# Local attention: the order of two ScalarE copies and of the residual additions on VectorE

## The diff under test

Two orders change; no operation is added or taken away. On ScalarE the first mixing copy stands ahead of the copy of projection 6 (`nxt(6)`), and the second ahead of `probs_hi_again(s, 1, 0)` and of the copy of projection 7. On VectorE both halves of the residual addition stand ahead of the first mixing subtraction; before, one stood behind the first, the other behind the third.

```diff
@@ ScalarE, step
                 probs_hi_again(s, 0, 1)
                 probs_hi(s, 1, first)
+                mixed_hi(s, 0, first)
                 nxt(6)
-                mixed_hi(s, 0, first)
+                mixed_hi(s, 1, first)
                 probs_hi_again(s, 1, 0)
                 nxt(7)
-                mixed_hi(s, 1, first)
                 probs_hi_again(s, 1, 1)
                 for j in range(2, JOBS):
                     mixed_hi(s, j, first)
@@ VectorE, step
                 probs_lo(s, 0)
-                mixed_lo(s, 0)
                 if behind:
                     residual(unit - 1, 0, first=isinstance(unit, int) and unit == 1)
+                    residual(unit - 1, 1, first=False)
+                mixed_lo(s, 0)
                 mixed_lo(s, 1)
                 probs_lo(s, 1)
                 for j in range(2, JOBS):
                     mixed_lo(s, j)
-                    if behind and j == 2:
-                        residual(unit - 1, 1, first=False)
                     if behind and j in (3, 4):
                         moments(unit - 1, j - 3)
```

## The computation

```python
q = (hidden_states @ Wq).reshape(bsz, q_len, NUM_HEADS, HEAD_DIM).transpose(0, 2, 1, 3)
k = (hidden_states @ Wk).reshape(bsz, q_len, NUM_HEADS, HEAD_DIM).transpose(0, 2, 1, 3)
v = (hidden_states @ Wv).reshape(bsz, q_len, NUM_HEADS, HEAD_DIM).transpose(0, 2, 1, 3)
scores = jnp.einsum('bhqd,bhkd->bhqk', q, k) * SCALING + mask
attn = jax.nn.softmax(scores.astype(jnp.float32), axis=-1).astype(q.dtype)
out = jnp.einsum('bhqk,bhkd->bhqd', attn, v)
out = out.transpose(0, 2, 1, 3).reshape(bsz, q_len, NUM_HEADS * HEAD_DIM)
return out @ Wo
...
x = _layernorm(x + _L0_attn_ref(x, L0_attn_Wq, L0_attn_Wk, L0_attn_Wv, L0_attn_Wo), axis=-1)
x = _layernorm(x + _L0_xattn_ref(...), axis=-1)
x = _layernorm(x + _L0_ffn_ref(...), axis=-1)
```

## Baseline

| what | value |
|---|---|
| time, median of 3 runs | 1700.36 us (1698.76 to 1703.14) |
| the profiled execution's own time | 1698.33 us |
| its span | 1696.6 us |
| PE (matmul) busy | 1530.4 us (90%) |
| DVE busy | 1002.0 us (59%) |
| ACT busy | 834.8 us (49%) |
| mean granted TensorE clock | 0.923 |
| L358 PE, first matmul of a mixing job, idle before it | 16.3 us, of which 16.0 behind DVE a_mix_lo L615 |
| L494 ACT, `mixed_hi` | 152.4 us in 256, 595 ns each |
| L615 DVE, `mixed_lo` | 175.3 us in 256, 690 ns each |
| L466 ACT, `copy_qk` | 152.8 us in 256, 597 ns each |

### Its profile

The page is one execution under the profiler, slowest core; times in us unless marked ns, Lnnn a source line. Parts: engine busy times, 40 slices in busy tenths (PEclk is TensorE's granted clock), DMA queues, the critical chain, the costliest instruction groups (busy, mean ns, idle before and its releaser), DMA issues. The chain is left out here.

```text
span 1696.6 us, 37158 instructions
## 1 busy us (share of the span) xinstructions
PE 1530.4 (90%) x13956; PEld 1399.4 (82%) x13956; DVE 1002.0 (59%) x1895; ACT 834.8 (49%) x1484; POOL 391.2 (23%) x430
## 2 busy tenths in 40 slices
PE   7999999999999999999999986999999968899750
PEld 6999999999899999999999975888888868767640
DVE  4555555555555465455555551789899963554437
ACT  5564654546546455454554631555555533521533
POOL 1111111011011111101101101444444420150657
PEclk9999999999999999999999986999999998755775
DMA  6101101110110110110010017222222114300447
GB/s 215 34 1 32 31 5 26 31 31 0 31 31 0 31 31 0 31 31 24 7 31 25 0 38 183 70 69 68 72 78 75 60 57 137 114 13 2 144 135 244
DMA packets 105309, 94.85 MB, mean 56 GB/s; under 512 B 17792, under 2 KB 103216, under 8 KB 105264
## 3 DMA queue, kind: packets, MB, share of 16 engines
q1 hardware_dynamic: 103728, 90.04, 18.1%
q0 software_dynamic: 1536, 4.20, 0.8%
HBM read 71.15 MB, written 23.07 MB: 56 GB/s over the span
## 5 line engine op out<-in xcount | busy, mean ns | idle before, releaser
L373 PE MATMUL a_ps_out<-a_wvo,a_mix_hi 128*128 128x512 f32 x1024 | 370.8, 397 | 0.9
L615 DVE TENSOR_TENSOR a_mix_lo<-a_ps_mix,a_mix_hi 128x512 fp32r<-128x512 f32 x256 | 175.3, 690 | 228.2 <-ACT a_mix_hi L494 227.2
L419 PE MATMUL a_ps_qk<-a_xT_hi,a_wqk_hi 128*128 128x256 f32 x1024 | 298.3, 291 | 2.5 <-POOL a_xT_lo L289 2.4
L419 PE MATMUL a_ps_qk<-a_xT_hi,a_wqk_lo 128*128 128x256 f32 x1024 | 290.1, 283 | 0.0
L419 PE MATMUL a_ps_qk<-a_xT_lo,a_wqk_hi 128*128 128x256 f32 x1024 | 289.7, 283 | 0.0
L375 PE MATMUL a_ps_out<-a_wvo,a_mix_lo 128*128 128x256 f32 x1024 | 288.4, 282 | 0.0
L466 ACT ACTIVATE carried<-a_ps_qk 128x512 f32<-128x512 f32 x256 | 152.8, 597 | 257.8 <-PE a_ps_qk L419 255.2
L494 ACT ACTIVATE a_mix_hi<-a_ps_mix 128x512 fp32r<-128x512 f32 x256 | 152.4, 595 | 189.1 <-PE a_ps_mix L359 189.1
L373 PEld LDWEIGHTS a_ps_out<-a_wvo,a_mix_hi 128*128 128x128 f32 x1024 | 193.4, 189 | 40.8 <-DVE a_y_and_res L627 3.6
L297 POOL TENSOR_TENSOR a_x_hl<-carried,a_x_hl 64x1024 fp32r<-64x1024 f32 x32 | 77.2, 2412 | 541.2 <-ACT a_x_hl L508 541.1
L419 PEld LDWEIGHTS a_ps_qk<-a_xT_hi,a_wqk_hi 128*128 128x128 f32 x1024 | 196.3, 192 | 5.0 <-issue 2.7
(11 more groups left out here) (263 smaller groups left out, 3254.8 us busy)
## 6 DMA issues: line engine op xcount, KB each, us to landing
carried<-x SPq DMA_DIRECT2D x32, 256.0 KB, 4.1
results<-l_zeros SPq DMA_DIRECT2D x16, 512.0 KB, 3.8
a_xT_raw<-xT SPq DMA_DIRECT2D x16, 256.0 KB, 3.6
a_y_and_res<-x SPq DMA_DIRECT2D x16, 256.0 KB, 2.7
x<-a_y_and_res SPq DMA_DIRECT2D x16, 256.0 KB, 2.2
l_x_nat<-x SPq DMA_DIRECT2D x16, 256.0 KB, 3.0
l_x_res<-x SPq DMA_DIRECT2D x16, 256.0 KB, 2.7
x<-l_y SPq DMA_DIRECT2D x16, 256.0 KB, 2.2
```

What stands on the lines that cost most here:

```text
L373: pe.matmul(ps_out[:, p, :, :], mix_hi[:, j % RING, hp, :], wvo[:, k, :, :], start=start, stop=False)
L419: last = pe.matmul(dst, w, v[:, c, :], start=(n == 0), stop=(n == 3 * KC - 1))
L615: dve.tensor_tensor(lo, src, hi, ALU.subtract).then_inc(mix_lo_done, 1)
```

## Timing with the edit

New time over old: 0.9919, so faster.

The changed kernel takes 1686.30 us (median of 6 runs, 1684.49 to 1689.61) against 1699.95 us before (median of 6 runs of the same comparison): ratio 0.9919, 95% interval 0.9907 to 0.9931, 13.7 us less. The profiled execution took 1686.38 us, its span is 1684.7 us.

What follows compares the result with a forecast made beforehand. TensorE was taken to bound the local attention; 20 us won in all, less some 3 us given back at the fifth mixing job, was put at about 18 us less: 1682 us, range 1673 to 1692 us.

Steps and rivals of the forecast that it cites:

- a stop of TensorE is the whole prize: Local attention: waits of the third mixing and first output jobs, 1.58 us a unit, 25 us at most to win.
- the first low part comes 0.49 us sooner: First mixing copy ahead of a projection copy on ScalarE: low part and third mixing job start 0.49 us sooner.
- the residual's wait of 0.27 us a unit: First output job in a unit's first step: its 0.27 us wait goes, with both additions in VectorE's idle time.
- the fifth mixing job gives back some 0.1 us a step: Third mixing copy 0.4 to 0.5 us later on ScalarE; fifth mixing job may wait 0.1 us a step, 3 us.
- the part ahead of the give-back: Local attention: 0.76 us won in a first step, 0.49 us in a second, 1.25 us a unit, 20 us in all.
- the slow restart behind a stop: TensorE in the local attention restarts slowly after a stop; named as working against the give-back, not counted as gain, no size.

## Afterwards

### Why the prediction was right in its direction and range, and which terms were off

The main cause: TensorE bounds the local attention, and it stopped at the third mixing job of every step until ScalarE and VectorE had split the first mixing result. With both mixing copies earlier on ScalarE that stop fell from 0.64 and 0.67 us to 0.16 and 0.18 us. The kernel became 13.7 us faster, 1699.95 to 1686.30 us. With the copies moved alone, the additions left in place, it took 1686.87 us, and the local attention became 12.1 us shorter of the 14.0: the ScalarE part is nearly all of the change.

- That a stop of TensorE is the whole prize: right. From the first scores to the last, the local attention took 946.4 us before and 932.4 us after. In the stretch behind the stops no weight load waits, a matmul is on record all the time and the granted clock is full, in both.
- That the first low part comes 0.49 us sooner: right, the stop shrank by 0.48 and 0.49 us in the two steps of a unit.
- That the residual's wait of 0.27 us a unit goes too and adds its 4.3 us to the sum: it went, but under half of it was added. The additions moved alone win 4.4 us (1700.67 to 1696.28 us), 3.9 us of it in the local attention. On top of the copies they win 1.9 us there (934.3 to 932.4 us) and 0.6 us in the whole time, which is within the spread. With the additions left behind, the first output job waits 0.26 us, and in that time the low part comes that the fifth mixing job would otherwise stop for. So this point and the next are in part the same loss, and don't add.
- That the fifth mixing job gives back some 0.1 us a step, 3 us in all: this is the term that was mis-sized. The stop is there and comes from the queue that was named: ScalarE waits 0.45 us for the second mixing result ahead of three more copies, one of them that of projection 7, and the third mixing copy stands behind them. But the stop measures 0.27 and 0.29 us. With the copy of projection 7 behind the third mixing copy the stop is gone and the kernel took 1678.54 us, 7.8 us less than the changed kernel. By the two gains it is 8.4 us, in the local attention alone 6.9 us. 7.8 us instead of 3 is 4.8 us, and the time was 4.3 us above the 1682 us forecast.

Why that term came out small: the forecast had the third low part ready about when TensorE arrives, and did not say whether at the matmul or at its weight load. The rows of the changed kernel show an unbroken start, at the second mixing job, and then the stop at the fifth.

```profile
298.58 0.19 PEld L358 LDWEIGHTS a_ps_mix<-a_pT_hi,a_x_hl 128*128 128x128 f32 x1
298.70 0.29 PE L358 MATMUL a_ps_mix<-a_pT_hi,a_x_hl 128*128 128x256 f32 x1
...
298.82 0.28 PE L359 MATMUL a_ps_mix<-a_pT_lo,a_x_hl 128*128 128x256 f32 x1
...
303.01 0.28 PE L375 MATMUL a_ps_out<-a_wvo,a_mix_lo 128*128 128x256 f32 x1
303.24 0.19 PEld L358 LDWEIGHTS a_ps_mix<-a_pT_hi,a_x_hl 128*128 128x128 f32 x1 [0.27 <-DVE a_mix_lo L615]
303.24 0.38 PE L358 MATMUL a_ps_mix<-a_pT_hi,a_x_hl 128*128 128x256 f32 x1
...
303.46 0.28 PE L359 MATMUL a_ps_mix<-a_pT_lo,a_x_hl 128*128 128x256 f32 x1
```

Unbroken, these matmuls follow each other at 0.12 us, so the first of the fifth job was due at about 303.13. It started at 303.24, and this 0.11 us is near the forecast 0.1 us. What waits is the weight load ahead of it: the low part ended at 303.19 us (it began at 302.50 and took 0.69) and the load began at 303.24, 0.27 us behind the end of the load before it. In an unbroken run the load comes first by some 0.12 us (298.58 and 298.70); behind a stop both start at once, at 303.24. So here the result had to be there that much sooner to cost nothing. The Trainium skill, "TensorE: Matmul & The Clock Gate", section "Step-by-step: what each phase is for", says that the engine can pull weight loads ahead of matmuls in flight, so that the next weights load while the current matmul runs; the trace agrees, with the 0.12 us. The second half of the price is the restart: the next matmul comes 0.22 us later (303.46) instead of 0.12, a loss of 0.10 us that the forecast named for a stop but counted nowhere. An estimate from these rows is 0.21 us a stop, 6.7 us in 32 steps, against the 6.9 to 8.4 us that the kernel without the stop won.

That the part ahead of the give-back was sized about right is seen where the copy of projection 7 was moved too: without the new stop the gain is 22.1 us, 20.9 us of it in the local attention, where the forecast had 20 us and said that the slow restart behind a stop was not counted. How much of it the residual additions carry in that kernel was not measured.

Not tried: the second mixing copy moved without the first; and, for the 0.15 to 0.18 us that still stand ahead of the third mixing job, other orders of ScalarE's copies of the second probabilities and of the first mixing copy.

### What to carry to other kernels

When a queue in program order is reordered to free one wait, follow the moved work to the next result on that queue: here the third mixing copy stood behind a copy that nobody needed soon, and it cost some 7 to 8 us. Waits in series behind one another need not add: price each alone and together, since the one that is removed may only have covered the next. Take the moment at which an operand is needed from the weight load, not from the matmul, and count the restart behind a stop as part of its price.

### What the runs showed that was not expected

Busy time of matmuls hardly tells these kernels apart. Windows of 360 us of the same stage (length, busy time of PE, PEld, DVE, ACT and POOL with counts, granted clock, DMA share, GB/s), first with the second mixing copy put back (1695.47 us):

```profile
220.00:580.00 360.00, 358.98 (x3145) 331.68 (x3144) 202.60 (x358) 193.56 (x328) 43.14 (x30) 1.00 0.08 22
```

then the full change (1686.30 us):

```profile
220.00:580.00 360.00, 359.83 (x3169) 335.12 (x3168) 204.59 (x360) 194.53 (x331) 43.14 (x30) 1.00 0.08 22
```

and with the copy of projection 7 moved as well (1678.54 us):

```profile
220.00:580.00 360.00, 359.96 (x3186) 337.36 (x3186) 205.65 (x360) 193.10 (x330) 45.48 (x31) 1.00 0.08 22
```

PE reads 358.98, 359.83 and 359.96 us, 0.3% from the first to the third and all but full in each, because the record of a matmul (0.28 us) is longer than the distance to the next (0.12 us) and covers a weight load's stop of 0.2 to 0.3 us. The weight loads, 331.68, 335.12 and 337.36 us, differ by 1.7% from the first to the third and stand in the order of the times. The Trainium skill, "Perfetto Trace Analysis", section "Identifying the Most-Contended Engine", says that matmul busy time is no good measure of how close TensorE is to its limit and names instead the arithmetic done as a share of the peak and the busy share of the weight loads. For the weight loads these three runs agree.
